# Two token tiles and one tile of sums turned by the DMA crossbar instead of TensorE, in an attention and feed-forward layer

### What is the reference?

```python
xn = _layernorm(x)
# attention, one head of width C = 1024, causal
q, k, v = xn @ Wq.T, xn @ Wk.T, xn @ Wv.T
attn = softmax(where(causal, (q @ k.T) * C ** -0.5, -inf))
a = attn @ v
# feed-forward: weights rounded to int4 steps, bias, and a rank-16 term
scale = max(abs(kernel)) / 7.0
w = clip(round(kernel / scale), -8, 7) * scale
f = xn @ w + bias + (xn @ A) @ B
out = x + a + f
```

### What was edited?

Two constants and the four lists of steps change. Token tiles 14 and 15, in the order in which tiles are normalised, are turned by the crossbar (`xd14`, `xd15` on SyncE's queue in place of `xt14`, `xt15` on TensorE and ScalarE), and so are the scaled sums of own tile 3 (`pd3` in place of `pt3` on TensorE and VectorE). The lists are also put in another order between the two score products of own tile 4 and the feed-forward products of own tile 4, and at the very end, where `w15.0` now stands ahead of `f15.1`. The other lines of TensorE's list differ by line breaks alone. The diff is cut in the lists of ScalarE, VectorE and SyncE.

```diff
@@ -34,8 +34,8 @@
 POOL_TILES = (1, 3, 5, 7, 9, 11, 13, 15)
 
 
-TILES_TURNED = 16
-SUMS_TURNED = (4, 5, 6, 7, 8, 9, 10, 11, 12, 13, 14)
+TILES_TURNED = 14
+SUMS_TURNED = (3, 4, 5, 6, 7, 8, 9, 10, 11, 12, 13, 14)
 PROB_TURNED = 8
 
 TWO_BANKS = 8
@@ -87,44 +87,44 @@
 wu0 ab0 ab1 ab2 ab3 ab4 ab5 ab6 ab7 m0.0 m0.1 m0.2 m0.3 m1.0 m1.1 m1.2 m1.3 m2.0 m2.1 m2.2 m2.3 mz0
 mz1 mz2 xt0 xt1 mz3 q0 q1 q2 q3 xt2 xt3 q4 q5 xt4 q6 q7 xt5 q8 q9 s0.0 q10 q11 q12 xt6 q13 q14 xt7
 xt8 q15 s1.0 s2.0 xt9 t0.0 s2.1 x0.0 t1.0 xt10 s3.0 x1.0 xt11 t2.0 s3.1 pt0 q16 t2.1 pt1 x2.0 x2.1
-q17 q18 xt12 q19 xt13 q20 pt2 q21 q22 xt14 q23 xt15 t3.0 s4.0 s4.1 t3.1 x3.0 s4.2 gm0 x3.1 s5.0 s5.1
-pt3 t4.0 s5.2 t4.1 x4.0 t4.2 x4.1 x4.2 s6.0 s6.1 t5.0 s6.2 t5.1 x5.0 t5.2 x5.1 x5.2 s6.3 s7.0 s7.1
-f0.0 w0.0 f0.1 w0.1 f1.0 w1.0 f1.1 w1.1 f2.0 w2.0 f2.1 w2.1 t6.0 s7.2 f3.0 w3.0 f3.1 w3.1 f4.0 w4.0
-f4.1 w4.1 t6.1 x6.0 t6.2 x6.1 s7.3 t6.3 x6.2 x6.3 f5.0 w5.0 f5.1 w5.1 t7.0 f6.0 t7.1 x7.0 t7.2 x7.1
-t7.3 x7.2 x7.3 w6.0 f6.1 w6.1 q24 q25 q26 q27 q28 q29 q30 q31 f7.0 s8.0 s8.1 w7.0 s8.2 s8.3 f7.1
-s8.4 s9.0 s9.1 w7.1 f8.0 s9.2 x8.0 s9.3 x8.1 s9.4 x8.2 x8.3 x8.4 s10.0 s10.1 f8.1 s10.2 x9.0 s10.3
-x9.1 s10.4 x9.2 x9.3 s10.5 x9.4 w8.0 w8.1 s11.0 s11.1 f9.0 x10.0 x10.1 x10.2 s11.2 s11.3 x10.3 s11.4
-s11.5 x10.4 x10.5 w9.0 f9.1 w9.1 q32 q33 q34 q35 q36 q37 q38 q39 x11.0 s12.0 s12.1 x11.1 s12.2 s12.3
-x11.2 s12.4 x11.3 s12.5 x11.4 s12.6 x11.5 s13.0 s13.1 f10.0 w10.0 s13.2 x12.0 s13.3 x12.1 s13.4
-x12.2 x12.3 s13.5 x12.4 s13.6 x12.5 x12.6 f10.1 w10.1 f11.0 w11.0 f11.1 w11.1 s14.0 s14.1 x13.0
-s14.2 s14.3 x13.1 s14.4 x13.2 x13.3 s14.5 x13.4 s14.6 s14.7 x13.5 x13.6 f12.0 w12.0 f12.1 w12.1
-s15.0 s15.1 x14.0 s15.2 s15.3 x14.1 s15.4 x14.2 x14.3 s15.5 x14.4 s15.6 s15.7 x14.5 x14.6 x14.7
-f13.0 w13.0 f13.1 w13.1 f14.0 f14.1 x15.0 x15.1 w14.0 w14.1 x15.2 x15.3 x15.4 x15.5 x15.6 x15.7
-f15.0 pt15 f15.1 w15.0 w15.1
+q17 q18 xt12 q19 xt13 q20 pt2 q21 q22 q23 t3.0 s4.0 s4.1 t3.1 x3.0 s4.2 x3.1 gm0 s5.0 s5.1 s5.2 t4.0
+s6.0 t4.1 x4.0 t4.2 x4.1 s6.1 x4.2 t5.0 s6.2 t5.1 x5.0 t5.2 x5.1 s6.3 x5.2 s7.0 s7.1 t6.0 t6.1 x6.0
+f0.0 w0.0 f0.1 w0.1 f1.0 w1.0 f1.1 w1.1 f2.0 w2.0 f2.1 w2.1 f3.0 w3.0 f3.1 w3.1 f4.0 w4.0 f4.1 w4.1
+s7.2 t6.2 x6.1 s7.3 t6.3 x6.2 x6.3 f5.0 w5.0 f5.1 w5.1 t7.0 f6.0 t7.1 x7.0 t7.2 x7.1 t7.3 x7.2 x7.3
+w6.0 f6.1 w6.1 q24 q25 q26 q27 q28 q29 q30 q31 f7.0 s8.0 s8.1 w7.0 s8.2 s8.3 f7.1 s8.4 s9.0 s9.1
+w7.1 f8.0 s9.2 x8.0 s9.3 x8.1 s9.4 x8.2 x8.3 x8.4 s10.0 s10.1 f8.1 s10.2 x9.0 s10.3 x9.1 s10.4 x9.2
+x9.3 s10.5 x9.4 w8.0 w8.1 s11.0 s11.1 f9.0 x10.0 x10.1 x10.2 s11.2 s11.3 x10.3 s11.4 s11.5 x10.4
+x10.5 w9.0 f9.1 w9.1 q32 q33 q34 q35 q36 q37 q38 q39 x11.0 s12.0 s12.1 x11.1 s12.2 s12.3 x11.2 s12.4
+x11.3 s12.5 x11.4 s12.6 x11.5 s13.0 s13.1 f10.0 w10.0 s13.2 x12.0 s13.3 x12.1 s13.4 x12.2 x12.3
+s13.5 x12.4 s13.6 x12.5 x12.6 f10.1 w10.1 f11.0 w11.0 f11.1 w11.1 s14.0 s14.1 x13.0 s14.2 s14.3
+x13.1 s14.4 x13.2 x13.3 s14.5 x13.4 s14.6 s14.7 x13.5 x13.6 f12.0 w12.0 f12.1 w12.1 s15.0 s15.1
+x14.0 s15.2 s15.3 x14.1 s15.4 x14.2 x14.3 s15.5 x14.4 s15.6 s15.7 x14.5 x14.6 x14.7 f13.0 w13.0
+f13.1 w13.1 f14.0 f14.1 x15.0 x15.1 w14.0 w14.1 x15.2 x15.3 x15.4 x15.5 x15.6 x15.7 f15.0 pt15 w15.0
+f15.1 w15.1
...
-t2.0 px1 e3.1 t2.1 al3 q16 ln6 px2 q17 q18 xt12 q19 xt13 ln7 q20 q21 q22 xt14 q23 xt15 t3.0 ln8 e4.0
-t3.1 e4.1 e4.2 px3 al4 e5.0 qa0 t4.0 qa1 t4.1 e5.1 t4.2 e5.2 qa2 px4 al5 qa3 e6.0 qa4 t5.0 t5.1 qa5
-t5.2 e6.1 qa6 e6.2 px5 qa7 al6 e6.3 e7.0 e7.1 ln9 t6.0 e7.2 t6.1 t6.2 ln10 t6.3 e7.3 al7 px6 t7.0
...
+t2.0 px1 e3.1 t2.1 al3 q16 ln6 px2 q17 q18 xt12 q19 xt13 ln7 q20 q21 q22 q23 t3.0 ln8 e4.0 t3.1 e4.1
+e4.2 px3 al4 e5.0 qa0 e5.1 t4.0 qa1 al5 t4.1 e5.2 qa2 t4.2 e6.0 qa3 px4 t5.0 qa4 t5.1 e6.1 qa5 t5.2
+e6.2 qa6 al6 e6.3 px5 qa7 t6.0 e7.0 t6.1 e7.1 ln9 t6.2 e7.2 ln10 t6.3 e7.3 al7 px6 t7.0 t7.1 t7.2
...
-mx4.1 ga0 mx4.2 al4 mx5.0 dg4 lt4 pt3 mx5.1 qd0 mx5.2 qd1 al5 qd2 mx6.0 dg5 qd3 lt5 qd4 mx6.1 qd5
-mx6.2 qd6 mx6.3 al6 mx7.0 qd7 dg6 lt6 mx7.1 nm16 nm17 w0.0 w0.1 st9.0 w1.0 w1.1 st9.1 w2.0 w2.1 nm18
...
+mx4.1 gs0 mx4.2 al4 ga0 mx5.0 dg4 lt4 mx5.1 qd0 mx5.2 al5 mx6.0 dg5 qd1 lt5 qd2 mx6.1 qd3 mx6.2 qd4
+qd5 mx6.3 al6 qd6 dg6 lt6 mx7.0 qd7 mx7.1 nm16 nm17 w0.0 st9.0 w0.1 w1.0 w1.1 st9.1 nm18 nm19 w2.0
...
-ld0 ld1 ld2 ld3 ld4 ld5 ld6 ld7 ld8 ld9 ld10 ld11 ld12 ld13 ld14 ld15 ld16 ld17 pd4 pd5 ld18 xd16
-ld19 xd17 ld20 xd18 ld21 xd19 xd20 ld22 xd21 ld23 pd6 pd7 xd22 xd23 td8.0 td8.1 td8.2 ld24 ld25
...
+ld0 ld1 ld2 ld3 ld4 ld5 ld6 ld7 ld8 ld9 ld10 ld11 ld12 ld13 ld14 ld15 ld16 ld17 xd14 xd15 pd3 pd4
+pd5 ld18 xd16 ld19 xd17 ld20 xd18 ld21 xd19 xd20 ld22 xd21 ld23 pd6 pd7 xd22 xd23 td8.0 td8.1 td8.2
```

More of the change, by code:

```diff
@@ L109 @@
 e0.0 q12 xt6 q13 q14 xt7 al0 q15 ln5 xt8 e1.0 t0.0 al1 xt9 e2.0 px0 t1.0 al2 xt10 e2.1 e3.0 xt11
-t2.0 px1 e3.1 t2.1 al3 q16 ln6 px2 q17 q18 xt12 q19 xt13 ln7 q20 q21 q22 xt14 q23 xt15 t3.0 ln8 e4.0
-t3.1 e4.1 e4.2 px3 al4 e5.0 qa0 t4.0 qa1 t4.1 e5.1 t4.2 e5.2 qa2 px4 al5 qa3 e6.0 qa4 t5.0 t5.1 qa5
-t5.2 e6.1 qa6 e6.2 px5 qa7 al6 e6.3 e7.0 e7.1 ln9 t6.0 e7.2 t6.1 t6.2 ln10 t6.3 e7.3 al7 px6 t7.0
[L113 to L117, removed]
+t2.0 px1 e3.1 t2.1 al3 q16 ln6 px2 q17 q18 xt12 q19 xt13 ln7 q20 q21 q22 q23 t3.0 ln8 e4.0 t3.1 e4.1
+e4.2 px3 al4 e5.0 qa0 e5.1 t4.0 qa1 al5 t4.1 e5.2 qa2 t4.2 e6.0 qa3 px4 t5.0 qa4 t5.1 e6.1 qa5 t5.2
+e6.2 qa6 al6 e6.3 px5 qa7 t6.0 e7.0 t6.1 e7.1 ln9 t6.2 e7.2 ln10 t6.3 e7.3 al7 px6 t7.0 t7.1 t7.2
+t7.3 px7 ln11 q24 q25 q26 q27 q28 q29 q30 q31 e8.0 e8.1 e8.2 e8.3 e8.4 al8 e9.0 e9.1 e9.2 e9.3 e9.4
+ln12 al9 px8 e10.0 e10.1 ln13 e10.2 e10.3 e10.4 ln14 e10.5 px9 al10 ln15 e11.0 e11.1 e11.2 e11.3
+e11.4 e11.5 al11 px10 q32 q33 q34 q35 q36 q37 q38 q39 e12.0 e12.1 e12.2 e12.3 e12.4 e12.5 e12.6 al12
+px11 e13.0 e13.1 e13.2 e13.3 e13.4 e13.5 e13.6 al13 px12 e14.0 e14.1 e14.2 e14.3 e14.4 e14.5 e14.6
+e14.7 al14 px13 e15.0 e15.1 e15.2 e15.3 e15.4 e15.5 e15.6 e15.7 al15 px14 px15
 """
@@ L123 @@
 st5.0 al0 nm8 st5.1 sc0 dg0 lt0 mx1.0 nm10 al1 mx2.0 dg1 lt1 mx2.1 sc1 al2 sc2 dg2 mx3.0 lt2 st6.0
-mx3.1 pt0 al3 st6.1 pt1 dg3 lt3 nm12 st7.0 sc3 st7.1 sc4 pt2 nm14 sc5 st8.0 sc6 st8.1 sc7 mx4.0 gs0
-mx4.1 ga0 mx4.2 al4 mx5.0 dg4 lt4 pt3 mx5.1 qd0 mx5.2 qd1 al5 qd2 mx6.0 dg5 qd3 lt5 qd4 mx6.1 qd5
-mx6.2 qd6 mx6.3 al6 mx7.0 qd7 dg6 lt6 mx7.1 nm16 nm17 w0.0 w0.1 st9.0 w1.0 w1.1 st9.1 w2.0 w2.1 nm18
-nm19 mx7.2 w3.0 st10.0 w3.1 st10.1 w4.0 w4.1 nm20 mx7.3 nm21 al7 dg7 lt7 w5.0 w5.1 st11.0 st11.1
+mx3.1 pt0 al3 st6.1 pt1 dg3 lt3 nm12 st7.0 sc3 st7.1 sc4 pt2 nm14 sc5 st8.0 sc6 st8.1 mx4.0 sc7
+mx4.1 gs0 mx4.2 al4 ga0 mx5.0 dg4 lt4 mx5.1 qd0 mx5.2 al5 mx6.0 dg5 qd1 lt5 qd2 mx6.1 qd3 mx6.2 qd4
+qd5 mx6.3 al6 qd6 dg6 lt6 mx7.0 qd7 mx7.1 nm16 nm17 w0.0 st9.0 w0.1 w1.0 w1.1 st9.1 nm18 nm19 w2.0
+w2.1 w3.0 w3.1 w4.0 w4.1 st10.0 mx7.2 st10.1 mx7.3 nm20 al7 nm21 dg7 lt7 w5.0 w5.1 st11.0 st11.1
 w6.0 nm22 nm23 w6.1 mx8.0 mx8.1 w7.0 mx8.2 mx8.3 mx8.4 al8 ap8.0 lt8 ap8.1 mx9.0 ap8.2 mx9.1 ap8.3
@@ L141 @@
 SYNC_ORDER = """
-ld0 ld1 ld2 ld3 ld4 ld5 ld6 ld7 ld8 ld9 ld10 ld11 ld12 ld13 ld14 ld15 ld16 ld17 pd4 pd5 ld18 xd16
-ld19 xd17 ld20 xd18 ld21 xd19 xd20 ld22 xd21 ld23 pd6 pd7 xd22 xd23 td8.0 td8.1 td8.2 ld24 ld25
[L144 to L148, removed]
+ld0 ld1 ld2 ld3 ld4 ld5 ld6 ld7 ld8 ld9 ld10 ld11 ld12 ld13 ld14 ld15 ld16 ld17 xd14 xd15 pd3 pd4
+pd5 ld18 xd16 ld19 xd17 ld20 xd18 ld21 xd19 xd20 ld22 xd21 ld23 pd6 pd7 xd22 xd23 td8.0 td8.1 td8.2
+ld24 ld25 td8.3 ld26 td8.4 ld27 td9.0 pd8 td9.1 td9.2 ld28 td9.3 td9.4 ld29 ld30 ld31 pd9 td10.0
+td10.1 td10.2 td10.3 td10.4 xd24 td10.5 xd25 xd26 xd27 xd28 xd29 xd30 xd31 td11.0 td11.1 pd10 td11.2
+td11.3 td11.4 td11.5 td12.0 pd11 td12.1 td12.2 td12.3 td12.4 td12.5 td12.6 td13.0 td13.1 td13.2
+td13.3 td13.4 pd12 td13.5 td13.6 td14.0 td14.1 td14.2 td14.3 pd13 td14.4 td14.5 td14.6 td14.7 td15.0
+td15.1 td15.2 td15.3 td15.4 pd14 td15.5 td15.6 td15.7
 """
```

### Where does the old version spend its time?

How to read it: one execution, slowest core, us unless ns; L and a number is a source line. 1 busy time by engine, 2 the same in 40 slices (tenths; PEclk the granted TensorE clock), 3 DMA queues, 4 the chain that set the end, 5 groups by cost and what they waited for, 6 DMA issues and landing times.

```text
span 469.9 us, 7610 instructions; the slowest of 8 cores (467.4 to 469.9 us)
## 1 busy us (share of the span) xinstructions
PE 456.2 (97%) x2374; PEld 221.9 (47%) x2374; DVE 211.5 (45%) x432; ACT 155.9 (33%) x334; POOL 91.2 (19%) x78
## 2 busy tenths in 40 slices
PE   4999999999989999999999999999999999999996
PEld 1344875555444444444444444444444444444442
DVE  3539978777874434311547682202423223223111
ACT  3554668557740112322314322223312022122001
POOL 0001320208933541220020020200000320200220
PEclk9899999999999999999999999999999999999999
DMA  7997599940128667350197479610220821511611
GB/s 182 320 341 250 169 301 303 198 153 2 25 40 233 197 224 185 110 155 2 23 224 194 137 161 184 144 45 1 41 57 13 182 85 24 129 46 40 132 76 46
DMA packets 68838, 63.12 MB, mean 134 GB/s; under 512 B 57376, under 2 KB 57504, under 8 KB 68032
## 3 DMA queue, kind: packets, MB, share of 16 engines
q1 hardware_dynamic: 63904, 44.22, 37.2%
q0 software_dynamic: 4896, 18.42, 12.9%
HBM read 42.76 MB, written 8.39 MB: 109 GB/s over the span
## 4 chain that ended last, share of the span: by engine, by line
PE 90%; POOL 5%; DMA 2%; issue 1%; DVE 1%; ACT 0%; SPq 0%; DVEq 0%; ACTq 0%; POOLq 0%
PE bank L517 23%; PE bank L480 22%; PE bank L549 12%; PE bank L541 12%; PE bank L467 11%; PE bank L377 6%; POOL xn L893 2%; POOL xn L896 2%; DMA xn<-wqk 2%; PE bank L439 1%; PE bank L395 1%; PE bank L415 1%; PE bank L497 1%; PE bank L525 0%; PE bank L487 0%
## 5 line engine op out<-in xcount | busy, mean ns | idle before, releaser
L480 PE MATMUL bank<-xnT,qT 128*128 128x512 bf16 (+1 forms) x528 | 116.4, 369 | 1.8 <-ACT pr L607 1.4
L703 DVE TENSOR_REDUCE negm<-bank 128x1 f32<-128x512 f32 (+1 forms) x72 | 47.5, 660 | 125.8 <-PE bank L480 109.7
L607 ACT ACTIVATE pr<-bank,negm 128x512 bf16<-128x512 f32 (+1 forms) x72 | 47.8, 664 | 143.3 <-DVE negm L703 143.1
L517 PE MATMUL bank<-xn,xs 128*128 128x512 bf16 x400 | 91.7, 379 | 0.0
L480 PEld LDWEIGHTS bank<-xnT,qT 128*128 128x128 bf16 x528 | 51.3, 98 | 59.4 <-issue 2.4
L517 PEld LDWEIGHTS bank<-xn,xs 128*128 128x128 bf16 x400 | 39.2, 98 | 46.1
L541 PE MATMUL bank<-weff,xnT 128*128 128x512 bf16 x256 | 60.3, 379 | 0.0
L467 PE MATMUL bank<-xnT,m_sb 128*128 128x512 bf16 (+1 forms) x320 | 57.9, 336 | 0.2 <-issue 0.2
L903 POOL DMA_DIRECT2D out<-xr x15 | 8.6, 571 | 237.0 <-DVE xr L753 237.0
L753 DVE TENSOR_TENSOR xr<-bank,xr 128x512 f32<-128x512 f32 x32 | 22.1, 691 | 71.0 <-PE bank L549 58.7
L467 PEld LDWEIGHTS bank<-xnT,m_sb 128*128 128x128 bf16 x320 | 30.8, 98 | 23.5 <-issue 0.7
(11 more groups left out here) (83 smaller groups left out, 385.6 us busy)
## 6 DMA issues: line engine op xcount, KB each, us to landing
xnT<-xall SPq DMA_DIRECT2D x18, 512.0 KB, 6.8
xr<-xown POOLq DMA_DIRECT2D x16, 512.0 KB, 3.9
out<-xr POOLq DMA_DIRECT2D x15, 512.0 KB, 3.9
xs<-xall SPq DMA_DIRECT2D x14, 512.0 KB, 7.2
xn<-wqk SPq DMA_DIRECT2D x8, 512.0 KB, 11.1
xnT<-wqk SPq DMA_DIRECT2D x8, 512.0 KB, 18.1
xn<-wker SPq DMA_DIRECT2D x4, 1024.0 KB, 14.2
wv_sb<-wvT POOLq DMA_DIRECT2D x2, 1024.0 KB, 16.7
```

What stands on the lines that cost most here:

```text
L480: mm = t.matmul(ps_s[n % 2][:, 0:w], q_of(p)[:, cc * 512 + (p % 4) * 128:cc * 512 + (p % 4 + 1) * 128], tokens_T[:, b, cc, 0:w], start=(cc ...
L517: mm = t.matmul(ps_px[h][:, :], prob[:, k * 128:(k + 1) * 128], xn[:, L * C + h * 512:L * C + (h + 1) * 512], start=(L == 0), stop=(last a ...
L607: s.activation(out=pr[n % 8][:, 0:w], in_=ps_s[n % 2][:, 0:w], func=AF.Exp, bias=negm[p % 2][:, b:b + 1], scale=1.0, accum_out=lsum[p % 2] ...
L703: v.reduce_max(negm[p % 2][:, b:b + 1], ps_s[n % 2][:, 0:w], axis=AX.X, negate=True).then_inc(v_mx, 1)
```

### How long did it take before?

| | before |
|---|---|
| time, median of 3 executions | 473.06 us |
| lowest | 471.28 us |
| profiled execution, its own time | 471.47 us |
| its span (slowest core; cores 467.4 to 469.9) | 469.9 us |
| TensorE busy | 456.2 us (97%) |
| VectorE busy | 211.5 us (45%) |
| ScalarE busy | 155.9 us (33%) |
| GpSimd busy | 91.2 us (19%) |
| TensorE on the chain that ended last | 90% of the span |
| GpSimd on that chain | 5% |

### What was expected?

TensorE, busy for 456.2 of 469.9 us, was taken to set the time. 1.35 + 1.42 - 0.8 - 1.1 = 0.9 us gained, from about 472.3 us, gave 471.4 us, range 468.8 to 474.0.

### Faster or slower?

The edit cost 1.8% of the run time.

| | before | after |
|---|---|---|
| time, median of 4 executions each, taken together | 472.38 us | 481.19 us |
| ratio, with its 95% interval | | 1.0178 [1.0151, 1.0204] |
| span of the slowest core | 469.9 us | 479.8 us |
| spans of all cores | 467.4 to 469.9 us | 472.8 to 479.8 us |
| TensorE busy | 456.2 us (97%) | 457.0 us (95%) |

The kernel became 8.8 us slower by these medians (8.4 us by the ratio), where 0.9 us of gain was predicted. One of the four executions of the kernel before took 539.92 us; it counts in the median and not in the ratio. The page of the profile after (its slowest core is core 7) shows where to look: the chain holds more of transfers (DMA 4%, before 2%), and one row has a wait that the page of before does not have.

What follows compares the result with a forecast made beforehand.

Steps and rivals of the forecast that it cites:

- 1.35 us of transposes leaves the path: Tiles 14 and 15 and sums of own tile 3: three groups of eight TensorE transposes, 0.45 us each, leave the path.
- the first sentence of the argument: Whole kernel: TensorE sets the time, being busy for 456.2 of 469.9 us.
- The crossbar side of the argument: A turn lands 5.4 us after issue; two in a row, about 11 us, and that of the sums stay hidden.
- 1.42 us of waiting is filled by the products of own tile 6: TensorE's 1.42 us wait before the last score chunk: products of own tile 6, now ahead of the feed-forward products, fill it.
- Quantising later by 0.8 us: Feed-forward weights: the maximum starting quantising comes behind one more 1.73 us product, less two transposes of 0.90 us: 0.8 us later.
- 1.1 us for the bare copy at the end: Kernel's end: w15.0 now ahead of f15.1, so VectorE's copy of the last turned sums lies bare, 1.1 us on the path.
- The wait of 0.8 us for the last quantised row: First feed-forward product: its last matmul needs that row, so TensorE waits 0 to 1.5 us, likely 0.8.
- the terms of the sum: Whole kernel: 1.35 + 1.42 - 0.8 - 1.1 = 0.9 us gained.

### Why was the prediction wrong?

The main cause of the 8.8 us: the new order of steps around the feed-forward products, not the crossbar turns. It makes TensorE wait for VectorE's copies that GpSimd holds up, and for residual rows that a burst of transfers holds up (7.07 us in the slowest core). With the order from the first of these products to own tile 7 put back and the turns kept, the kernel took 473.11 us; with the changed order 481.19; before 472.38. The forecast was 471.4 us, from 468.8 to 474.0. Point by point:

- **1.35 us of transposes leaves the path: the work left, the time did not.** With the crossbar turns alone the kernel took 472.39 us against 471.84 (ratio 1.0012 [0.9992, 1.0032]). The step that failed is the first sentence of the argument, that TensorE, busy for 97%, sets the time everywhere. In the stretch in question the chain that ends last runs through GpSimd, which quantises the feed-forward weights: with the turns it starts 19.2 to 22.7 us after the turn of token tile 12, without them 19.7 to 19.9, and the first feed-forward product comes 29 us behind that in both. TensorE only waits longer within that time. The crossbar side of the argument held so far: two turns landed in 8.3 and 9.4 us (forecast: 11 us for both) and no instruction waited for them; whether they slowed the token loads beside them is open.
- **1.42 us of waiting is filled by the products of own tile 6: failed, and became the first part of the loss.** This wait, ahead of the last score chunk, did go. But the moved products brought waits of their own, 1.61 us for VectorE's diagonal copies and 0.88 us for ScalarE's copy between their two groups. The copies took 2.82 instead of 0.73 us, because the first of the four took 2.33 us: in core 0 it began at 132.17 us and ended at 134.50 us, and GpSimd's bias add ended at 134.45 us. That add itself took 3.20 instead of 2.35 us, having begun at 131.25 us while VectorE's last but one quantised row ran to 132.25 us. By these times the add stood until the row was through, and the copy until the add was. The Trainium skill, "SBUF — State Buffer", section "SBUF: two separate sides", says that GpSimd shares a pair of ports with VectorE's operations that have two SBUF inputs or run in a two-port mode, under an exclusive lock, and that whoever comes second is blocked for the whole instruction; the trace agrees, the end of the blocked copy lying within 0.05 us of the end of the add, but does not show in which mode the copy ran. In six cores TensorE's clock went from 2.4 to 1.2 GHz after these waits (granted clock 0.52 from 136.5 to 139.7 us in core 0) and the next product took 3.2 instead of 1.73 us. With the bias add moved ahead of the quantising, the copies took 0.73 us, the wait of 1.61 us and the fall of the clock were gone, the stretch ahead of the first feed-forward product lost nothing against before, and the kernel took 478.1 us: this part is worth about 3.1 us by the medians.
- **Not in the prediction at all: the loads that the new order sets off sooner; the second part of the loss.** The forecast read the lists for TensorE's own steps and looked at no transfer but the three turns. VectorE's list has the normalisation of token tiles 18 and 19 ahead of the adds of feed-forward tile 2 now, not behind them. It frees buffers, so SyncE's two loads and two crossbar turns go out 19 us after the first feed-forward product and not 22.5 us. The load of tile 3's residual rows, which GpSimd issues 19 to 20 us after that product, used to stand 3 us ahead of them and landed in about 4 us; now it goes out 0.1 to 1.1 us behind the first of them, its rows are there after 5.6 to 11.9 us, and in the slowest core TensorE waits 7.07 us and runs the next product in 3.28 us at 1.2 GHz instead of 1.73 us. 7.07 + 1.55 = 8.62 us is that core's whole loss between the first feed-forward product and the next group of query products. Other cores lose at a second place: in core 0 TensorE waits only 0.42 us there, but 3.73 us at the last probability product of own tile 6, since the late rows of tile 4 hold up VectorE's adds and the new list has a score maximum behind them. With tiles 18 and 19 put back by themselves the kernel took 477.71 us: this part is worth about 3.5 us by the medians.
- **The loss at the residual rows goes with the order of the load and the burst.** Two simpler explanations were tried and fell. The early burst alone does not do it: in the kernel before, with tiles 18 and 19 sooner, the load still went out 0.1 to 0.7 us ahead and the time was 472.36 us. That five feed-forward tiles stand in a row is not needed either: with the old order of products and the sooner burst, seven cores had the load 2.1 to 4.6 us behind it and waited 1.0 to 9.6 us; the eighth had it 0.7 us ahead and did not wait. How long TensorE waits does not follow from the distance alone.
- **Quantising later by 0.8 us, and 1.1 us for the bare copy at the end: about right.** Quantising starts 1.1 us later against the turn of tile 12 (20.8 instead of 19.7 us). The wait of 0.8 us for the last quantised row shows, at 0.9 to 1.0 us, where the feed-forward products are in the old order; in the changed kernel the waits ahead of the products cover it. The copy of the last turned sums is waited for 1.01 us.
- **The range** ended at 474.0 us since it was made of the terms of the sum alone; the two parts that made the loss were no terms of it.

The two parts come to 6.6 us by the medians of two kernels that each undo one. Both sizes are rough: the ratios of these kernels, 1.0117 [1.0066, 1.0168] and 1.0131 [1.0091, 1.0170], overlap with the changed kernel's 1.0178 [1.0151, 1.0204], and that they add up was not tried. Of the remaining 2.2 us the bare copy is 1.0 us. With tiles 18 and 19 put back, waits of 0.2 to 1.6 us at the last probability product of own tile 6 stay; no run puts VectorE's maximum back alone.

### What carries over to other kernels?

Moving steps within one engine's list also moves the transfers that those steps set off and the moments at which two engines meet: when a reorder is costed, list for each moved step which buffer it frees, which load goes out with that, and which load that somebody waits for it now stands ahead of. A short operation on the path is worth its length in the place where it stood; beside another engine's long operation it can take far longer (here a copy 2.33 instead of 0.24 us), so look at what runs beside the new place. And a share of 97% says nothing of a stretch in which another engine's chain ends last: there, work taken from the busy engine turns into waiting.

### What did the runs show of the hardware?

- A 128x128 copy of VectorE that takes 0.24 us took 2.33 us beside a GpSimd add, and the add 3.20 instead of 2.35 us beside a VectorE operation. With the add moved ahead of the quantising the two took 0.24 and 2.35 us again.
- A load of 512 KB from GpSimd's queue was there after about 4 us (3.6 to 5.2) when issued 1.9 us or more ahead of two loads and two crossbar turns on SyncE's queue, after 3.9 to 7.6 us when issued less than 1 us ahead, and after 5.2 to 14.4 us when issued behind them. In the 13 us of core 7 that hold its load of 11.7 us the 16 DMA engines were 94% busy and moved 136 GB/s, where the stretch ahead moved 177 GB/s at 62%:

```profile
139.00:157.00 18.00, 18.00 (x85) 8.19 (x84) 7.43 (x13) 0.88 (x4) 6.42 (x5) 1.00 0.62 177
157.00:170.00 13.00, 9.10 (x43) 3.92 (x40) 2.39 (x4) 0.00 (x0) 1.21 (x3) 0.97 0.94 136
170.00:176.00 6.00, 2.83 (x7) 1.02 (x8) 1.29 (x2) 0.00 (x0) 3.33 (x3) 0.50 0.75 223
```

- The Trainium skill, "DMA: Bandwidth & Descriptors", section "Queues, rings and completion order", says that each DMA engine takes turns between the queues that have work for it, a packet at a time. The traces are in line with it, as a load slows when others are in flight (about 4 us against 5.2 to 14.4 us); how much of that is the turns' own slowness, no run here separates.
- The clock of TensorE fell to 1.2 GHz in six cores after waits of 1.61 and 0.88 us close together, and in two cores with the same two waits it did not (granted clock 1.00 from 137 to 141 us in cores 5 and 7).
